# Half tiles of two CIN layers side by side in PE's array, and another order of layer 2's units

### What is the reference?

```python
def cin(x, Ws, bs):                       # x: 512 x 39 x 16, float32
    h, outs = x, []
    for i, (W, b) in enumerate(zip(Ws, bs)):
        z = einsum('bfd,bgd->bfgd', x, h)             # every field times every row of h
        cur = relu(einsum('bfgd,fgl->bld', z, W) + b) # contract over f and g, 128 channels
        h, direct = (cur[:, :64], cur[:, 64:]) if i < 2 else (h, cur)
        outs.append(direct)
    return concatenate(outs, axis=1).sum(-1)          # 512 x 256
z = cin(e, [W0, W1, W2], [b0, b1, b2])
y = relu(relu(concat([z, dense_ctx]) @ W_top1 + b) @ W_top2 + b) @ W_top3
```

### What was edited?

Tile 0 of layers 1 and 2 now holds field 19 in both halves of its 128 partitions; the other 19 tiles hold the other 38 fields. Layer 1 multiplies only rows 64 to 127 of tile 0; layer 2 makes a product of 64 rows of its own (kind H, buffer `half`), which PE multiplies at the start of the next step, directly ahead of layer 1's half. So no tile has a padded half, and layer 2 has 19 full tiles and one half. Layer 2's units go from `NSDSNSDSNN` to `NNSDNSHDSNN` (the first N is of one tile, one S fewer, one N more), layer 1's from `SNDSNSDSNN` to `NSDSNSDSNN`. A copy of field 19 is stored ahead of each chunk's rows in DRAM by one more small DMA. The first chunk's second load of `pair_x` is in two parts. At the end, two of four products of the dense layer come behind layer 2's half.

```diff
-ROWS_X = FIELDS + WRAP
+ROWS_X = 1 + FIELDS + WRAP
-BLOCKS = ((32, 96, 0), (0, 32, TILES), (96, P, TILES))
+HALF = FIELDS // 2
+BLOCKS = ((32, 96, 1 + HALF), (0, 32, 0), (96, P, 0))
+def field_at(tile, partition):
+    if tile == 0:
+        return HALF
+    return HALF + tile if 32 <= partition < 96 else tile - 1
-KINDS = {1: "SNDSNSDSNN", 0: "SDSN", 2: "NSDSNSDSNN"}
+KINDS = {1: "NSDSNSDSNN", 0: "SDSN", 2: "NNSDNSHDSNN"}
...
+def units_of(layer, place):
+    tiles = TILES if layer else TILES0
+    t, units = 1 if layer == 2 else 0, []
+    for kind in KINDS[layer]:
+        if kind == "H":
+            units.append(Unit(layer, kind, 0, 1, place + len(units)))
+            continue
+        n = min(UNIT - t % UNIT, tiles - t)
+        units.append(Unit(layer, kind, t, n, place + len(units)))
+        t += n
...
-GATHERS_AFTER = (1, 1, 1, 1, 1, 2, 0, 1, 1, 1)
+GATHERS_AFTER = (1, 1, 1, 1, 1, 2, 1, 1, 1)
...
+                j, lane = divmod(HALF, LANES)
+                dst = bass.AP(x_dram.tensor, c * ROWS_X * COLS, [[DIM, CHUNK_B], [1, DIM]])
+                sp.dma_start(dst, looked_up[lane * CHUNK_B:(lane + 1) * CHUNK_B, u, j, :]).then_inc(x_stored[u], 16)
...
+                if c == 0 and part == 1:
+                    load_tiles(c, t0, t0 + UNIT, pair_x_loaded[part])
+                    load_tiles(c, t0 + UNIT, t1, first_rest_loaded)
+                    return
...
+                    if part == 0:
+                        sp.wait_ge(half_ready, s.c + 1)
                     load_field_x(s.c + 2, s.u, part)
...
             def finish_layer2(s):
-                act.wait_ge(whole_used, WHOLE.done(s.c, LAYER[2][-1]))
+                act.wait_ge(half_used, s.c + 1)
...
             def product(s, unit):
+                if unit.kind == "H":
+                    if s.c >= 1:
+                        dve.wait_ge(half_used, s.c)
+                    nc.vector.tensor_tensor(half[:], field_x[0:HIDDEN, s.u, 0], hidden2[0:HIDDEN], ALU.mult
+                                            ).then_inc(half_ready, 1)
+                    return
...
                 if unit.kind == "N":
                     pe.wait_ge(whole_ready, WHOLE.done(s.c, unit))
+                    if unit.layer == 1 and unit.first:
+                        nc.tensor.matmul(dst, w[HIDDEN:P, 0], v[HIDDEN:P, 0], start=True, stop=False)
+                        tiles = tiles[1:]
...
+            def half_of_layer2(s):
+                pe.wait_ge(half_ready, s.c + 1)
+                nc.tensor.matmul(acc_of(2, s)[:], w_half[:], half[:], start=False, stop=True).then_inc(half_used, 1)
...
                         pe.wait_ge(drained[0], s.c + 1)
+                        if s.c >= 1:
+                            pe.wait_ge(*made(s, unit))
+                            half_of_layer2(STEPS[s.c - 1])
...
+            half_of_layer2(LAST)
+            for m in range(TOP1 // P // 2, TOP1 // P):
+                top1(m, wt1_sb[:, 0], sums[:, 0])
```

More of the change, by code:

```diff
@@ L25, with __init__ @@
 WRAP = WRAP_GATHERS * LANES
-ROWS_X = FIELDS + WRAP
+ROWS_X = 1 + FIELDS + WRAP
 TILES = -(-FIELDS // 2)
-BLOCKS = ((32, 96, 0), (0, 32, TILES), (96, P, TILES))
+HALF = FIELDS // 2
[4 more added lines that the diff above has]
+    return HALF + tile if 32 <= partition < 96 else tile - 1
 UNIT = 2
-KINDS = {1: "SNDSNSDSNN", 0: "SDSN", 2: "NSDSNSDSNN"}
+KINDS = {1: "NSDSNSDSNN", 0: "SDSN", 2: "NNSDNSHDSNN"}
 AHEAD_OF_STEP = {1: 0, 0: 1, 2: 0}
 class Unit:
[L43 to L47, removed]
+    def __init__(self, layer, kind, t0, n, place):
+        self.layer, self.kind, self.place, self.t0, self.n = layer, kind, place, t0, n
         self.rows = P if layer else ROWS0
         self.split = kind in "SD"
+        self.first = self.last = False
+def units_of(layer, place):
[8 more added lines that the diff above has]
+        t += n
+    assert t == tiles
+    units[0].first = units[-1].last = True
+    return units
 UNITS = []
 for _layer in (1, 0, 2):
-    for _i, _kind in enumerate(KINDS[_layer]):
-        UNITS.append(Unit(_layer, _i, _kind, len(UNITS)))
+    UNITS += units_of(_layer, len(UNITS))
 LAYER = {layer: [u for u in UNITS if u.layer == layer] for layer in (0, 1, 2)}
+HALF_UNIT = next(u for u in UNITS if u.kind == "H")
 def of_kinds(kinds):
@@ L71 @@
 SUMS_OF_LAST = 3
-LAST_SUMS0 = 6
-DRAIN = {2: 4, 0: 2}
+LAST_SUMS0 = 7
+DRAIN = {2: 4, 0: 3}
 AHEAD_GATHERS = 7
-GATHERS_AFTER = (1, 1, 1, 1, 1, 2, 0, 1, 1, 1)
+GATHERS_AFTER = (1, 1, 1, 1, 1, 2, 1, 1, 1)
 X_TO_PSUM = 8
@@ L104 @@
 FIELD_PARTS = len(LAYER[1]) // PART
+assert FIELD_PARTS * PART * UNIT == TILES
 WHOLE = Ring("N", WHOLE_SLOTS)
@@ L125, in __init__, with units @@
         self.more = c + 1 < CHUNKS
-    def units(self, kinds="NSD"):
+    def units(self, kinds="NSDH"):
         return [u for u in of_kinds(kinds) if self.c + AHEAD_OF_STEP[u.layer] < CHUNKS]
@@ L162, in build @@
         w_whole = sb("w_whole", [P, len(WHOLE.members), UNIT, CHANNELS])
+        w_half = sb("w_half", [HIDDEN, CHANNELS])
+        half = sb("half", [HIDDEN, COLS])
         w_hi = sb("w_hi", [P, len(HI.members), UNIT, CHANNELS], F32R)
@@ L227, in build @@
         pair_x_loaded = [sem("pair_x_part0_loaded"), sem("pair_x_part1_loaded")]
+        first_rest_loaded = sem("first_rest_of_pair_x_loaded")
         field_x_loaded = [[sem(f"field_x{u}_part{g}_loaded") for g in range(FIELD_PARTS)] for u in range(2)]
@@ L238, in build @@
         whole_used = sem("whole_used")
+        half_ready = sem("half_ready")
+        half_used = sem("half_used")
         z_ready = sem("z_ready")
@@ L257, in build @@
         TOP_LOADS = 7
-        STORE_INC = 4 * 16
+        STORE_INC = 5 * 16
         PAIR_X_INC = 16
@@ L337, in store_x @@
                 sp.wait_ge(gathered_early[u], (turn + 1) * 16 * WRAP_GATHERS)
-                store(0, 0, WRAP_GATHERS, LANES)
-                store(FIELDS, 0, WRAP_GATHERS, LANES)
-                sp.wait_ge(gathered_late[u], (turn + 1) * 16 * (GATHERS - WRAP_GATHERS))
-                store(WRAP, WRAP_GATHERS, GATHERS - 1, LANES)
-                store((GATHERS - 1) * LANES, GATHERS - 1, GATHERS, LAST_LANES)
+                store(1, 0, WRAP_GATHERS, LANES)
+                store(1 + FIELDS, 0, WRAP_GATHERS, LANES)
@@ new lines, in store_x @@
+                j, lane = divmod(HALF, LANES)
+                assert j < WRAP_GATHERS
+                dst = bass.AP(x_dram.tensor, c * ROWS_X * COLS, [[DIM, CHUNK_B], [1, DIM]])
+                sp.dma_start(dst, looked_up[lane * CHUNK_B:(lane + 1) * CHUNK_B, u, j, :]).then_inc(x_stored[u], 16)
+                sp.wait_ge(gathered_late[u], (turn + 1) * 16 * (GATHERS - WRAP_GATHERS))
+                store(1 + WRAP, WRAP_GATHERS, GATHERS - 1, LANES)
+                store(1 + (GATHERS - 1) * LANES, GATHERS - 1, GATHERS, LAST_LANES)
@@ L344, in load_pair_x, with load_tiles @@
+            def load_tiles(c, t0, t1, loaded):
+                src = bass.AP(x_dram.tensor, (c * ROWS_X + 1 + t0) * COLS,
+                              [[COLS, FIELDS], [TILES0 * COLS, PER_TILE], [1, (t1 - t0) * COLS]])
+                sp.dma_start(pair_x[:, t0:t1].rearrange("p t c -> p (t c)"), src).then_inc(loaded, 16)
             def load_pair_x(c, part):
                 t0, t1 = ((0, UNIT), (UNIT, TILES0))[part]
+                if c == 0 and part == 1:
+                    load_tiles(c, t0, t0 + UNIT, pair_x_loaded[part])
+                    load_tiles(c, t0 + UNIT, t1, first_rest_loaded)
+                    return
@@ L348, in load_pair_x @@
                 if part == 0:
-                    src = bass.AP(x_dram.tensor, c * ROWS_X * COLS, [[COLS, FIELDS], [0, PER_TILE], [1, COLS]])
+                    src = bass.AP(x_dram.tensor, (c * ROWS_X + 1) * COLS, [[COLS, FIELDS], [0, PER_TILE], [1, COLS]])
                     sp.dma_start(pair_x[:, TILES0], src).then_inc(x_f_loaded, 16)
-                src = bass.AP(x_dram.tensor, (c * ROWS_X + t0) * COLS,
-                              [[COLS, FIELDS], [TILES0 * COLS, PER_TILE], [1, (t1 - t0) * COLS]])
@@ L353, in load_pair_x @@
-                sp.dma_start(pair_x[:, t0:t1].rearrange("p t c -> p (t c)"), src
-                             ).then_inc(pair_x_loaded[part], 16)
+                load_tiles(c, t0, t1, pair_x_loaded[part])
             def load_field_x(c, u, part):
@@ L375, in _ @@
                 load_pair_x(0, part)
-            sp.wait_ge(pair_x_loaded[1], PAIR_X_INC)
+            sp.wait_ge(first_rest_loaded, PAIR_X_INC)
             for part in range(FIELD_PARTS):
@@ L403, in _ @@
                 for part in range(FIELD_PARTS):
-                    sp.wait_ge(*made(s, LAYER[2][(part + 1) * PART - 1]))
+                    for unit in LAYER[2]:
+                        if unit.t0 + unit.n == (part + 1) * PART * UNIT:
+                            sp.wait_ge(*made(s, unit))
+                    if part == 0:
+                        sp.wait_ge(half_ready, s.c + 1)
                     load_field_x(s.c + 2, s.u, part)
```

(33 more changed lines are left out.)

### What does the profiler show before the change?

The page is one execution under the profiler, slowest core; times in us unless marked ns, Lnnn a source line. Parts: engine busy times, 40 slices in busy tenths (PEclk is TensorE's granted clock), DMA queues, the critical chain, the costliest instruction groups (busy, mean ns, idle before and its releaser), DMA issues.

```text
span 674.6 us, 6357 instructions
## 1 busy us (share of the span) xinstructions
PE 606.4 (90%) x2022; PEld 376.7 (56%) x2022; DVE 545.5 (81%) x511; ACT 346.0 (51%) x397; POOL 531.8 (79%) x323
## 2 busy tenths in 40 slices
PE   0278899998989999998989999998989999999997
PEld 0034565565656665565656665565656665665552
DVE  2346988888898988888899988888899988989550
ACT  4034656464564656464564656464564656564323
POOL 6756897979889797989989797989989795657240
PEclk9979999999999999999999999999999999999999
DMA  6599889796979796979979796969796986912000
GB/s 224 135 259 278 208 208 226 193 244 164 241 172 233 173 219 161 244 150 232 204 183 235 181 243 151 229 153 238 159 254 161 234 201 176 224 29 67 0 1 0
DMA packets 58984, 122.96 MB, mean 182 GB/s; under 512 B 39243, under 2 KB 42315, under 8 KB 46582
## 3 DMA queue, kind: packets, MB, share of 16 engines
q1 hardware_dynamic: 52850, 117.63, 71.6%
q0 software_dynamic: 5120, 1.29, 1.7%
q10 hardware_dynamic: 980, 3.63, 1.5%
HBM read 120.58 MB, written 1.94 MB: 182 GB/s over the span
## 4 chain that ended last, share of the span: by engine, by line
POOL 57%; issue 24%; PE 14%; DMA 4%; SPq 1%; ACT 1%; DVE 0%; POOLq 0%; ACTq 0%
POOL z_lo L297 39%; POOL looked_up L286 18%; PE acc L634 11%; DMA pair_x<-x_scratch 1%; DMA field_x<-x_scratch 1%; PE zp L698 1%; SPq L362 0%; DMA looked_up<-in_table,rows_all 0%; ACT z_hi L461 0%; PE acc L666 0%; DMA bases_sb<-in_bases 0%; PE hidden L703 0%; PE x_psum L666 0%; PE hidden L666 0%; PE spare L666 0%
## 5 line engine op out<-in xcount | busy, mean ns | idle before, releaser
L297 POOL TENSOR_TENSOR z_lo<-z,z_hi 128x1024 fp32r<-128x1024 f32 (+1 forms) x158 | 378.1, 2395 | 84.6 <-ACT z_hi L461 82.8
L634 PE MATMUL acc<-whole,w_whole 128*128 128x512 f32 (+1 forms) x542 | 249.8, 595 | 0.0
L461 ACT ACTIVATE z_hi<-z 128x1024 fp32r<-128x1024 f32 (+1 forms) x158 | 167.3, 1059 | 153.0 <-DVE z L554 128.7
L554 DVE TENSOR_TENSOR whole<-field_x,hidden 128x1024 f32<-128x1024 f32 x128 | 155.5, 1215 | 67.5 <-ACT hidden L439 39.9
L634 PE MATMUL acc<-z_hi,w_hi 128*128 128x512 f32 (+1 forms) x474 | 186.8, 475 | 4.5 <-ACT z_hi L461 4.5
L634 PE MATMUL acc<-z_lo,w_hi 128*128 128x512 f32 (+1 forms) x474 | 153.6, 405 | 30.8 <-POOL z_lo L297 27.2
L286 POOL DMA_INDIRECT looked_up<-in_table,rows_all x160 | 153.0, 956 | 31.1 <-issue 28.9
L554 DVE TENSOR_TENSOR z<-field_x,hidden 128x1024 f32<-128x1024 f32 x128 | 155.2, 1213 | 5.5 <-ACT hidden L439 5.5
L634 PEld LDWEIGHTS acc<-whole,w_whole 128*128 128x128 f32 (+1 forms) x542 | 102.8, 190 | 93.2 <-issue 85.3
L634 PE MATMUL acc<-z_hi,w_lo 128*128 128x512 f32 (+1 forms) x474 | 147.9, 393 | 0.0
L634 PEld LDWEIGHTS acc<-z_hi,w_hi 128*128 128x128 f32 (+1 forms) x474 | 89.4, 189 | 63.4 <-issue 39.7
(11 more groups left out here) (40 smaller groups left out, 93.0 us busy)
## 6 DMA issues: line engine op xcount, KB each, us to landing
field_x<-x_scratch SPq DMA_DIRECT2D x80, 512.0 KB, 14.6
field_x<-x_scratch SPq DMA_DIRECT2D x160, 256.0 KB, 16.8
pair_x<-x_scratch SPq DMA_DIRECT2D x16, 1170.0 KB
pair_x<-x_scratch SPq DMA_DIRECT2D x16, 468.0 KB
pair_x<-x_scratch SPq DMA_DIRECT2D x16, 234.0 KB
field_x<-in_w ACTq DMA_DIRECT2D x2, 1280.0 KB, 9.6
looked_up<-in_table,rows_all POOLq DMA_INDIRECT x160, 7.8
x_scratch<-looked_up SPq DMA_DIRECT2D x32, 40.0 KB, 19.2
```

The costliest lines, as they stand in the source:

```text
L297: nc.gpsimd.tensor_tensor(z_lo[at, LO.slot(s.c, unit), 0:unit.n], z[at, Z.slot(s.c, unit), 0:unit.n], z_hi[at, HI.slot(s.c, unit), 0:unit. ...
L461: nc.scalar.activation(z_hi[at, slot, 0:unit.n], src, ACT.Copy).then_inc(hi_ready, 1)
L554: nc.vector.tensor_tensor(dst, x, h, ALU.mult).then_inc(ready, 1)
L634: done = nc.tensor.matmul(dst, w[at, k], v[at, k], start=start and k == 0, stop=stop and k == unit.n - 1)
```

### What were the times without the change?

| what | us |
|---|---|
| median of 3 runs | 677.68 (676.85 to 681.24) |
| the profiled execution, its own time | 676.38 |
| its span in the trace | 674.6 |
| PE busy | 606.4 (90%) |
| DVE busy | 545.5 (81%) |
| POOL busy | 531.8 (79%) |
| ACT busy | 346.0 (51%) |

### What was predicted before the run?

The prediction took PE's work plus about 1.9 us per step of waiting for POOL as the bound. PE's 0.3 us and 1.4 us of waits gave 1.7 us per step, times sixteen 27 us: 651 us, range 638 to 667.

### What happened to the run time?

Run time went down by 2.6%.

The changed kernel took 659.62 us (median of 4 runs, 658.47 to 664.71) against 677.98 us in the same session: a ratio of 0.9744, with a 95% interval of 0.9688 to 0.98. The forecast was 651 us. The profiled execution took 659.0 us, its span is 657.2 us.

The account below looks back on a forecast made before the run.

Parts of the forecast that it names:

- A step is PE's work plus POOL's lateness.: Middle of the run: a step of 38.02 us is PE's work plus about 1.9 us of waiting for POOL.
- Of the 1.9 us of waiting per step, 1.2 to 1.9 us go.: PE's waits for POOL: one subtraction of 2.395 us leaves each step, layer 2 starts with more lead; 1.2 to 1.9 us go.
- PE's work falls by 0.1 to 0.5 us per step.: PE per step: split unit made whole +0.33 us, padded tile dropped -0.86; -0.53, or -0.1 if halves overlap only partly.
- the sum: Per step 0.3 us from PE and 1.4 us from waits, 1.7 us; times sixteen, 27 us, giving 651 us.
- DVE, with 0.1 us more work, stays under PE.: DVE per step: same products, one in two halves, about +0.1 us; with 33.8 us it stays under PE.
- The way to a slower kernel, 683 us: Halves run serially, +0.33 us per step (5 us), POOL wait moves to another unit: 683 us; slower given 0.06.

### Why was the prediction right in direction and 8.6 us short?

The forecast was 651 us (638 to 667), a gain of 27 us; the kernel took 659.62 us against 677.98 us, a gain of 18.4 us. The main cause of the gain is that POOL was relieved: one of its ten subtractions per step, 2.39 us, is gone, and layer 2's split units come later. POOL's share of the chain that ended last fell from 57% to 13%. The unit kinds and their order alone, with padded half tiles as before, gave a ratio of 0.9608 (interval 0.9562 to 0.9654); the half tiles with layer 1's new order, but with the tenth subtraction back, gave 0.9946. Which part is due to the subtraction and which to the later place of the split units, no run separates.

The main cause of the shortfall is a third limit, the loop of transfers on SP's queue: the field loads for layers 1 and 2, then the stores of a later chunk behind them, then the load of `pair_x` (the fields for layer 0) that needs those stores. It moves 7.4 MB per turn at some 200 GB/s, turns in about 37 us, and DVE waits 2.9 us per step for it. With 1.57 MB per step of field loads left out, the loop turned in 30.0 us where nothing held it and the same change took 645.91 us, while the kernel before did not change at all (ratio 1.0).

Point by point:

- *A step is PE's work plus POOL's lateness.* Right for the kernel before: a step was 38.02 us, of which PE was idle for 1.9 us, nearly all of it behind POOL, and cutting its loads by 1.57 MB per step left its time at 677.98 us.
- *Of the 1.9 us of waiting per step, 1.2 to 1.9 us go.* Right. PE's wait for POOL in the whole run fell from 27.2 to 7.4 us, and in the changed kernel with fewer loads PE is busy for 35.67 of 35.78 us. Without the transfers in the way, a step lost 2.24 us, more than the 1.7 forecast: 1.78 us of idle time and 0.46 us of PE's busy time.
- *PE's work falls by 0.1 to 0.5 us per step.* By the prices in the traces it fell by 0.14 us, so the middle that the sum used, 0.3 us, was too much: one split unit made whole costs 0.33 us, and the pair of half tiles saves 0.47 us against two padded tiles. The other 0.3 us by which PE's busy time fell are not taken apart. The halves do overlap, with starts 10 ns apart, but the pair costs 1.25 us where one full tile costs 0.86. The Trainium skill, page "TensorE: Matmul & The Clock Gate", section "Measured speedup vs the span model", would put the span of such a pack at one matmul's duration and a few ns. The common start agrees with that; the 1.25 us do not, if a full tile's 0.86 us is taken for the duration. The Trainium skill, page "TensorEngine Tiling (Array Packing)", section "Key Properties", says that changing the tiling mode drains the engine. Of the 0.39 us more, 0.09 us lie ahead of the pair and 0.10 us behind it, which could be such drains, and 0.20 us in it; no run took them apart.
- *DVE, with 0.1 us more work, stays under PE.* Its work did: 33.6 us per step. But it fell into a new wait of 2.9 us per step for a transfer, which the step counted nowhere.
- *The step that failed: the sum had two limits, PE and POOL, and stopped there.* It took 1.7 us off every step without asking what the transfers need once a step is 36.3 us. The trace of before had the answer: over thirteen turns the loop took 36.5 us in the mean, only 1.5 us under the step, with its transfers at 199 GB/s as after the change. The first two steps of the kernel after still ran at 35.5 and 35.8 us, the eleven behind them at 37.1 us in the mean. The sum also put the change's new store, the copy of field 19, at nothing. With this store left out, and two of the three blocks of field loads reading one row on, the change took 654.12 us, a ratio of 0.9602 (0.9551 to 0.9653) against 0.9744; the one trace of it, of its longest run, has no shorter loop (36.8 us against 36.7), so how the store costs this time stays open.
- *The way to a slower kernel, 683 us: halves one behind the other and a wait that merely moves.* It did not happen in that form. But a wait did move, to DVE and the transfers, and took back over 40% of the gain: with 1.57 MB less to load per step the time falls by another 13.7 us.

That the time lies in the range owes something to luck: PE and POOL gave up more than was forecast, and the loop, which the sum did not have, took back more than that surplus.

The half tiles, half of the diff, hardly matter. With fewer loads the kernel took 645.91 us with them and 647.8 us with padded tiles; PE saves 0.47 us per step, and most of that comes back as waits for POOL's low parts. With all loads in place, the change without its new store and the unit kinds alone have the same ratio, 0.9602 and 0.9608.

What stays open: whether the whole change or the unit kinds alone is faster with all loads in place. Of the second, three runs took 650.28 to 654.63 us and two 670.12 and 672.13 us; the first took between 658.47 and 664.71 us. What makes the second's runs differ by 20 us is open too.

### What carries over to other kernels?

Before pricing a shorter step, list the period of every loop in it, the one of the transfers too. A queue whose engine waits some 10 us in each turn can still be within 2 us of the limit: here SP waited for gathers while the loads ahead in its queue went on, and the loop's length went with its bytes, 30.0 us for 5.8 MB and 37.1 us for 7.4 MB. In this kernel, taking an operation off the engine that was late and moving its work later was worth more than trimming the engine that waits for it. And half tiles in the array's rows took 0.47 us off PE's work per step but only 0.1 us off the step, because PE then waited for POOL.

### What did the runs show of the hardware?

- Two float32 matmuls of 64 rows, 512 columns and 128 channels, in different halves of the array's rows, start 10 ns apart and add 1.25 us to PE's time among full tiles; a matmul over all 128 rows takes 0.86 us, and one tile split into three float32r passes 0.695 us.
- The issue of a 2 KB store on SP's queue took 11.36 us behind fifteen field loads, and 0.5 us at the least; a 40 KB store landed 22.3 us after its issue there. With a fifth of the bytes of a step left out, the free loop took 30.0 us instead of some 36 to 37, at nearly the same rate (192 and 199 GB/s).
- The transfers that were left out had not slowed the kernel before: with 20% fewer bytes per step it took the same time to 0.1%.
